# A transformer layer on one core: token load ahead of the weights, bursts three tiles wide, and attention quarters in reverse order

## The chip, the core and the metric

The kernel runs on one core of a Trainium2 chip. A core has five engines that run side by side, each with its own instruction stream: TensorE (PE, matrix products; its weight loads are listed as PEld), VectorE (DVE), ScalarE (ACT), GpSimd (POOL) and SyncE (SP), which here only issues DMA transfers. Engines wait for one another through semaphores. The metric is the device time of the whole program in microseconds; lower is better.

## The reference

One transformer layer over x of shape 8 x 512 x 128, float32. `_L0_attn_ref` is causal attention of 16 heads of 8 with rotary embedding and relative positions clipped to 32; `_L0_ffn_ref` is a mixture of eight experts, two chosen for each token.

```python
xn = _layernorm(x)
q, k, v = rope(xn @ w_q.T) / sqrt(8), rope(xn @ w_k.T), xn @ w_v.T     # 16 heads
scores = q.k + q.rel[clip(k - q, -32, 32)]      # causal
attn = softmax(scores)
ctx = attn @ v + einsum(attn, rel);  a = ctx @ w_o.T
P = softmax(xn @ Wg); top 2 of 8, renormalised
y = sum over the two experts e of P_e * (gelu(xn @ W1[e] + b1[e]) @ W2[e] + b2[e])
out = x + a + y
```

## The kernel before

**One list for all engines.** `schedule()` (L59) writes one list of items, and each engine walks the list and executes what is its own, in that order. So the order of items is the order on every engine, and a wait on one engine holds back all that is behind it there.

**Attention.** The work is cut into 16 units (`U`): unit u is batch u // 2 and one half of its heads. A unit has 24 tiles (`NK`). `tile(k)` (L42) gives a block j of 32 queries and which of two head groups it holds: tiles 0 to 7 are blocks 0 to 7 with both groups, tiles 8 to 23 are blocks 8 to 15 with one group each. A block sees 32 (j + 1) keys, so tiles grow through the unit from 32 to 512 keys. Four blocks make a quarter Q; `ENDS = [4, 8, 16, 24]` says after which tile a quarter ends. For each tile:

- "S": TensorE computes scores (`scores`, L958) into one of three PSUM buffers, and VectorE takes the row maximum (`reduce_max`, L768). The scores of a tile wait until the tile three earlier has been through Exp.
- "E": ScalarE's Exp with row sums into `P[Q % 2]` (L628). At the first tile of a quarter it waits until the near store of the quarter two earlier has landed, as that buffer is used again.
- "T": two tiles later VectorE transposes the probabilities into `PT[Q % 2]` (`transpose_probs`, L778).
- "NS": after a quarter's last Exp, SyncE stores the 64 columns by the diagonal to DRAM ("near store", 128 KB, L459). After the fourth it waits for all of them and loads them back skewed, as the band.
- "PV": five tiles after a quarter's end TensorE multiplies with the values (`values`, L979): 8, 16, 24 or 32 products for quarters 0 to 3.

In the next unit come the row sums ("RS", tile 6), GpSimd's spread of the values of a later unit ("VZ", tile 7), SyncE's loads of the unit after ("LS", tiles 8, 10 and 14: queries, keys, 1 MB of bias), VectorE's transposition of the band ("BD", tile 12), and the product with it and the row-sum product ("RV" and "rs", tile 14). In even units a side list gives one step per tile from tile 4 on: projections of the next batch, of which the rotary part runs on VectorE and GpSimd (`rotate`), then four "qr" products that need GpSimd's first rotated copy. The output product "o" follows; SyncE stores its result ("ZS") at tile 20.

**Experts.** In unit 0 VectorE routes all tokens in steps 0 to 5 ("RT", one per tile from tile 0; "tot0" is a product between steps 2 and 3). From position 8 on, GpSimd issues one of 64 scatters per tile ("SC"), which sort the tokens by expert into DRAM (`xg_d`). At position 76 SyncE loads the second weights of all experts, 2 MB ("W2"); at 77 it loads the first 512 sorted tokens ("FX 0"), GpSimd loads first weights of four blocks ("FL"), and TensorE turns the tokens at once ("fT0"). Both SyncE loads wait until the scatters have landed.

The expert work is 71 blocks of 128 tokens, four to a burst, so 18 bursts. Burst q starts at position 80 + 11 q (one later where that is tile 14). At the start stand three h products (`h`: tokens times first weights); then one score tile, then the next score tile, then the rest of the burst: Gelus on ScalarE, y products on TensorE, additions on VectorE, the next tokens' turn. The Exps of those two tiles come after the burst, so ScalarE changes its table to Gelu and back once per burst. The third h block's Gelu waits for the first y product, which frees its buffer. PSUM buffers of these products are used in turn, three of them.

```python
        if p - 1 in bursts:
            burst(bursts[p - 1])
        if p not in bursts:
            its.extend(late)
```

**The end.** From position 292 on, every 12 tiles ("XG") GpSimd gathers the expert results of one batch, and nine tiles later ("XC") VectorE adds them in eight instructions. For the last batch, the load of x ("XB"), XC, the row sums and the band of unit 15 stand behind the loop, in this order, then the row-sum product and the last output product.

## Time and profile before

| | us |
|---|---|
| median of 3 runs | 850.83 (848.03 to 852.11) |
| profiled execution | 849.17 |
| its span, first to last instruction | 847.4 |

```profile
PE 617.2 (73%) x10380; PEld 449.6 (53%) x10380; DVE 522.2 (62%) x1199; ACT 444.2 (52%) x1410; POOL 325.8 (38%) x311
...
PE   3485576763578877888778988887888697686663
DVE  2738687653266755656555555655555877787982
ACT  0212365443366566676476666667667545463640
```

The first line is busy time, share of the span and number of instructions. The strips are the span in 40 slices of 21 us; a digit is the busy share in tenths. Units 0 to 15 begin near 63, 115, 148, 196, 261, 317, 364, 425, 481, 540, 588, 643, 678, 719, 755 and 790 us. Position p is tile p mod 24 of unit p // 24. In a timeline row the columns are start, length, engine, line, operation, tile written and tiles read, count, and in brackets the idle time ahead of it and what ended it.

### The profile page before, as it was taken

The page shows a single profiled execution, that of the slowest core. Times are in us where ns is not written, and L with a number is a line of the kernel's source. Part 1 is how long each engine was busy: PE and PEld are TensorE (multiplying, and loading weights), DVE is VectorE, ACT ScalarE, POOL GpSimd, SP SyncE. Part 2 cuts the span into 40 slices and gives each one's busy share as a digit, 9 for nine tenths or more (in the row PEclk, how much of TensorE's full clock was granted, in tenths as well). Part 3 has the DMA queues.
Part 4 walks back from the last instruction along what each step waited for, and adds up shares of the span by engine and source line. Part 5 has one row for each costly group of instructions (what it writes and reads, how often), then busy time and mean ns, then how long its engine had stood idle before and what let it go on. Part 6 is the DMA issues. An engine that isn't in the chain of part 4 may idle for free. (4 is left out here: it accounts for less than half of the span.)

```text
span 847.4 us, 25575 instructions
## 1 busy us (share of the span) xinstructions
PE 617.2 (73%) x10380; PEld 449.6 (53%) x10380; DVE 522.2 (62%) x1199; ACT 444.2 (52%) x1410; POOL 325.8 (38%) x311
## 2 busy tenths in 40 slices
PE   3485576763578877888778988887888697686663
PEld 2372353452456565665656656666667455354442
DVE  2738687653266755656555555655555877787982
ACT  0212365443366566676476666667667545463640
POOL 1810777885011622126021243211440336555330
PEclk9857697877799999999999999999999889776876
DMA  7693248748585847964677468588775766879622
GB/s 226 245 347 108 73 130 219 172 124 230 168 180 136 220 115 214 206 156 128 148 222 190 119 145 170 139 226 179 175 186 147 159 135 176 218 160 225 152 64 50
DMA packets 206533, 143.62 MB, mean 169 GB/s; under 512 B 142992, under 2 KB 181008, under 8 KB 204112
## 3 DMA queue, kind: packets, MB, share of 16 engines
q1 hardware_dynamic: 194336, 103.62, 50.3%
q0 software_dynamic: 9776, 31.81, 13.6%
q10 hardware_dynamic: 2304, 6.55, 2.1%
q8 instruction: 83, 1.36, 0.7%
q14 instruction: 34, 0.28, 0.1%
HBM read 90.82 MB, written 53.28 MB: 170 GB/s over the span
## 5 line engine op out<-in xcount | busy, mean ns | idle before, releaser
L642 ACT ACTIVATE P<-S,nmax 128x160 f32<-128x160 f32 (+15 forms) x512 | 246.5, 486 | 282.3 <-DVE nmax L773 161.6
L794 DVE STREAM_TRANSPOSE PT<-P 128x320 f32<-128x320 f32 (+11 forms) x384 | 207.6, 541 | 13.5 <-ACT P L642 10.8
L968 PE MATMUL S<-kst,qst 72*32 72x32 bf16 (+15 forms) x2048 | 149.2, 311 | 90.0 <-ACT P L642 84.8
L976 PE MATMUL S<-bias_s,id_s 128*32 128x64 f32 (+1 forms) x3072 | 193.4, 328 | 4.7 <-issue 4.7
L773 DVE TENSOR_REDUCE nmax<-S 128x1 f32<-128x288 f32 (+7 forms) x256 | 140.3, 548 | 69.2 <-PE S L976 67.0
L559 POOL DMA_INDIRECT ffn<-in_w1x,widx x71 | 67.7, 954 | 261.3 <-DVE ffn L853 252.0
L968 PEld LDWEIGHTS S<-kst,qst 72*32 72x32 bf16 x2048 | 57.1, 102 | 185.3 <-ACT P L642 148.2
L976 PEld LDWEIGHTS S<-bias_s,id_s 128*32 128x32 f32 x3072 | 107.6, 122 | 15.9 <-issue 6.9
L621 ACT ACTIVATE ffn<-M,ffn 128x128 f32<-128x128 f32 x284 | 81.2, 369 | 41.4 <-PE M L949 37.6
L642 ACT ACTIVATION_READ_ACCUMULATOR P<-S,nmax 128x1 f32 x512 | 100.7, 197 | 0.0
L949 PE MATMUL M<-w_s,ffn 128*128 x568 | 76.9, 284 | 21.8 <-ACTq L624 21.8
L991 PE MATMUL CX<-PT,vz 128*32 128x128 f32 (+3 forms) x2560 | 88.8, 286 | 3.9 <-DVE PT L794 3.8
L776 DVE TENSOR_REDUCE nmax<-S 128x2 f32<-128x64 f32 (+7 forms) x128 | 56.2, 439 | 56.0 <-PE S L976 54.7
L991 PEld LDWEIGHTS CX<-PT,vz 128*32 128x32 f32 x2560 | 83.1, 126 | 9.1 <-DVE PT L794 4.6
L949 PEld LDWEIGHTS M<-w_s,ffn 128*128 128x128 f32 x568 | 68.6, 194 | 31.2 <-issue 31.2
L568 POOL DMA_INDIRECT ffn<-y_d,slot_i x64 | 62.3, 973 | 54.8 <-DVE ffn L884 38.3
L946 PE MATMUL M<-ffn 128*128 128x128 f32 x568 | 75.4, 286 | 6.7 <-ACTq L599 2.4
L946 PEld LDWEIGHTS M<-ffn 128*128 128x128 f32 x568 | 69.3, 198 | 15.0 <-issue 14.7
L552 POOL DMA_INDIRECT xg_d<-w_s,slot_i x64 | 62.2, 971 | 18.6 <-issue 18.3
L853 DVE TENSOR_TENSOR ffn<-M,ffn 128x128 f32<-128x128 f32 x71 | 20.7, 292 | 65.8 <-PE M L949 60.1
L936 PE MATMUL M<-relq_s,rot 128*32 128x128 f32 x1024 | 43.1, 317 | 24.3 <-issue 23.2
L514 POOL TENSOR_TENSOR rot<-rot_a,rot_b 128x512 f32<-128x512 f32 x16 | 20.4, 1273 | 97.9 <-DVEq L688 97.9
(122 smaller groups left out, 624.4 us busy)
## 6 DMA issues: line engine op xcount, KB each, us to landing
bias_s<-bias_d SPq DMA_DIRECT2D x64, 264.0 KB
near_d<-P SPq DMA_DIRECT2D x128, 128.0 KB
qst<-part_q SPq DMA_DIRECT2D x48, 192.0 KB
kst<-part_k SPq DMA_DIRECT2D x48, 192.0 KB
bias_d<-qr_s SPq DMA_DIRECT2D x16, 528.0 KB, 4.6
band<-near_d SPq DMA_DIRECT2D x64, 128.0 KB
xg_d<-band ACTq DMA_DIRECT2D x9, 512.0 KB, 8.3
ffn<-xg_d SPq DMA_DIRECT2D x18, 256.0 KB, 5.3
```

What stands on the lines that cost most here:

```text
L552: nc.gpsimd.indirect_dma_start(out=xg_d, out_offset=bass.IndirectOffsetOnAxis(ap=slot_i[:, k, t:t + 1], axis=0), in_=xn_all[:, t, :], in_o ...
L559: nc.gpsimd.indirect_dma_start(out=w1s[blk % NW][:, :], out_offset=None, in_=w1x, in_offset=bass.IndirectOffsetOnAxis(ap=widx[:, blk:blk + ...
L568: nc.gpsimd.indirect_dma_start(out=gat[k][:, t, :], out_offset=None, in_=y_d, in_offset=bass.IndirectOffsetOnAxis(ap=slot_i[:, k, NI * b + ...
L621: nc.scalar.activation(hT[n % 2][:, f, :], m[:, 128 * f:128 * f + 128], ACT.Gelu, bias=w1s[n % NW][:, F + f:F + f + 1]).then_inc(gelu_done, 1)
L642: ins = nc.scalar.activation(P[Q % 2][:, base:base + n], S[s % NS][:, 256 * o:256 * o + n], ACT.Exp, bias=nmax[:, s % NS, g:g + 1], accum_ ...
L773: nc.vector.tensor_reduce(nmax[:, s % NS, gs_[0]:gs_[0] + 1], S[s % NS][:, 0:n], axis=AX.X, op=ALU.max, negate=True).then_inc(s_reduced, 1)
L794: nc.vector.transpose(dst, src).then_inc(t_done, 1)
L946: last = mm(part(f), w1s[n % NW][:, 128 * f:128 * f + 128], xgT[n // 4 % 2][:, 128 * (n % 4):128 * (n % 4) + 128], start=True, stop=True)
L949: last = mm(part(0), hT[n % 2][:, f, :], w2_s[:, bass.ds(regs["w"][n % 4] + D * f, D)], start=(f == 0), stop=(f == FC - 1))
L968: mm(m[C * a:C * a + C, 256 * o:256 * o + n], qst[i][0:KS, 2 * a + g, C * j:C * j + C], kst[i][0:KS, 2 * a + g, 0:n], start=(o == 0), stop ...
L976: last = mm(dst, id_s[:, C * a:C * a + C], near, start=False, stop=True, skip_group_check=True)
L991: last = mm(CX[hb][r0:r0 + C, 128 * Q + lo:128 * Q + 128], vz[u % 2][:, kb, g, :], PT[Q % 2][:, g, kb, lo:128], start=(Q == 0 and kb < 2), ...
```

## The change

- `ORDER = [3, 2, 1, 0]` and `ENDS = [8, 16, 20, 24]`: a unit works quarter 3 first (tiles 0 to 7, one group each), then quarter 2 (8 to 15), quarter 1 (16 to 19) and quarter 0 (20 to 23). Within a quarter blocks still ascend. `quarter(k)` gives place and quarter; buffers and waits follow it.
- A burst spans three tiles: the scores of three tiles come ahead of the rest of the burst, and the three Exps after it. Bursts start every 12 positions from 80, so at tiles 8 and 20 of units 3 to 11.
- FX 0 is issued at position 74, ahead of W2 and the FL loads; fT0 comes at 79. Routing steps 3, 4 and 5 move from positions 3, 4, 5 to 6, 7, 8, the scatters' first from 8 to 10.
- XG starts at 298 with a step of 10. The last batch's XB and XC join that rhythm (positions 368 and 377), and unit 15's row sums come right after its last transposition.

```diff
@@ -32,18 +32,25 @@
 JP = JG + 1
 NW = 4
 LV = 3
-FFN_AT, FFN_STEP = 3 * NK + 8, 11
-XC_AT, XC_STEP = 12 * NK + 4, 12
+ORDER = [3, 2, 1, 0]
+ENDS = [8, 16, 20, 24]
+FFN_AT, FFN_STEP = 3 * NK + 8, 12
+XC_AT, XC_STEP = 12 * NK + 10, 10
 BS = 4
 POOL_SET = 1
 WQ = [384, 512]
 
 
+def quarter(k):
+
+    i = [k < e for e in ENDS].index(True)
+    return i, ORDER[i]
+
+
 def tile(k):
-    return (k, [0, 1]) if k < 8 else (8 + (k - 8) // 2, [(k - 8) % 2])
-
-
-ENDS = [4, 8, 16, 24]
+    i, Q = quarter(k)
+    n = k - (ENDS[i - 1] if i else 0)
+    return (4 * Q + n, [0, 1]) if Q < 2 else (4 * Q + n // 2, [n % 2])
 
 
 def split(name):
@@ -110,11 +117,11 @@
         its.extend([("LB", c), ("M", f"xT{c}"), ("D", f"xT{c}"), ("GT", c)] + zeros[c - 1:c])
         if c == 3:
             its.extend([("LX", 1), ("LS", 3), ("LS", 4), ("LS", 5)])
-    route = {i: i for i in range(6)}
+    route = {0: 0, 1: 1, 2: 2, 6: 3, 7: 4, 8: 5}
     bursts = {}
     for q in range((NBLK + BS - 1) // BS):
         p = FFN_AT + FFN_STEP * q
-        bursts[p + (p % NK == 14)] = q
+        bursts[p + (2 if p % NK == 13 else 1 if p % NK == 14 else 0)] = q
     last = NK * U
     late = []
     for p in range(last + LT + LV + 1):
@@ -124,9 +131,9 @@
         if p < last:
             its.append(("S", u, k))
             late.append(("E", u, k))
-        if p - 1 in bursts:
-            burst(bursts[p - 1])
-        if p not in bursts:
+        if p - 2 in bursts:
+            burst(bursts[p - 2])
+        if p not in bursts and p - 1 not in bursts:
             its.extend(late)
             for x, u_, k_ in late:
                 for Q in range(4):
@@ -135,6 +142,8 @@
             late = []
         if LT <= p < last + LT:
             its.append(("T", *divmod(p - LT, NK)))
+        if p == last + LT:
+            its.append(("RS", U - 1))
         if p >= LT + LV:
             u_, k_ = divmod(p - LT - LV, NK)
             if k_ + 1 in ENDS:
@@ -167,23 +176,23 @@
             if route[p] == 3:
                 both("tot0")
             its.append(("RT", route[p]))
-        if 8 <= p < 8 + 2 * NT:
-            its.append(("SC", p - 8))
-        if p == FFN_AT - 4:
-            its.append(("W2",))
-        if p == FFN_AT - 3:
-            its.extend([("FX", 0)] + [("FL", i) for i in range(NW)])
+        if 10 <= p < 10 + 2 * NT:
+            its.append(("SC", p - 10))
+        if p == FFN_AT - 6:
+            its.extend([("FX", 0), ("W2",)] + [("FL", i) for i in range(NW)])
+        if p == FFN_AT - 1:
             both("fT0")
             its.append(("FX", 1))
         if p - 4 in bursts and BS * bursts[p - 4] % 4 == 4 - BS and (BS * bursts[p - 4]) // 4 + 2 < NQ:
             its.append(("FX", (BS * bursts[p - 4]) // 4 + 2))
         if p >= XC_AT and (p - XC_AT) % XC_STEP == 0 and (p - XC_AT) // XC_STEP < B:
-            its.append(("XG", (p - XC_AT) // XC_STEP))
-        if p - 9 >= XC_AT and (p - 9 - XC_AT) % XC_STEP == 0 and (p - 9 - XC_AT) // XC_STEP < B - 1:
+            b = (p - XC_AT) // XC_STEP
+            its.extend(([("XB", b)] if b == B - 1 else []) + [("XG", b)])
+        if p - 9 >= XC_AT and (p - 9 - XC_AT) % XC_STEP == 0 and (p - 9 - XC_AT) // XC_STEP < B:
             its.append(("XC", (p - 9 - XC_AT) // XC_STEP))
-        if p not in bursts:
+        if p not in bursts and p - 1 not in bursts:
             step()
-    its.extend([("XB", B - 1), ("XC", B - 1), ("RS", U - 1), ("BD", U - 1), ("RV", U - 1)])
+    its.extend([("BD", U - 1), ("RV", U - 1)])
     both(f"rs{U - 1}", f"o{B - 1}")
     return its
 
@@ -457,10 +466,11 @@
                     after(sp, xgT_ready, q)
                     sp.dma_start(xg_s, xg_d.rearrange("(q i p) d -> q p i d", i=4, p=128)[q]).then_inc(xg_in, 16)
                 elif x_[0] == "NS":
-                    u, Q = x_[1:]
+                    u, at = x_[1:]
+                    Q = ORDER[at]
                     w, pitch = WQ[Q % 2], JG * WIN + R
-                    sp.wait_ge(s_exped, NK * u + ENDS[Q])
-                    if Q == 0:
+                    sp.wait_ge(s_exped, NK * u + ENDS[at])
+                    if at == 0:
                         after(sp, band_in, 64 * (u - 1))
                     if u == 0 and Q == 0:
                         sp.wait_ge(pool_set, 2)
@@ -469,7 +479,7 @@
                         src = bass.AP(p_.tensor, p_.offset + g * w + 4 * Q * C, [[C + 8 * w, 128], [2 * w + C, 4], [1, WIN]])
                         dst = bass.AP(n_.tensor, n_.offset + (8 * Q + g) * WIN, [[pitch, 128], [2 * WIN, 4], [1, WIN]])
                         sp.dma_start(dst, src).then_inc(near_out[Q % 2], 16)
-                    if Q == 3:
+                    if at == 3:
                         for i in range(2):
                             sp.wait_ge(near_out[i], 64 * (u + 1))
                         after(sp, bandT_ready, u)
@@ -628,8 +638,8 @@
                 elif x_[0] == "E":
                     u, k = x_[1:]
                     j, gs = tile(k)
-                    s, n, Q = NK * u + k, C * (j + 1), j // 4
-                    w = 4 * u + Q
+                    s, n, (at, Q) = NK * u + k, C * (j + 1), quarter(k)
+                    w = 4 * u + at
                     if k == 0:
                         after(act, rs_ready, u - 1)
                     if k == 0 or k in ENDS:
@@ -777,12 +787,12 @@
 
             def transpose_probs(u, k):
                 j, gs_ = tile(k)
-                s, Q = NK * u + k, j // 4
-                w, kbs = 4 * u + Q, 2 * WQ[Q % 2] // 64
+                s, (at, Q) = NK * u + k, quarter(k)
+                w, kbs = 4 * u + at, 2 * WQ[Q % 2] // 64
                 dve.wait_ge(s_exped, s + 1)
                 if k == 0 or k in ENDS:
                     after(dve, pv_done, w - 1)
-                    if w == 1:
+                    if u == 0 and Q == (1 if ORDER[0] == 0 else 3):
                         dve.wait_ge(gate_filled, B)
                         for c in range(1, B):
                             dve.wait_ge(xnT_out[c], 16)
@@ -976,10 +986,11 @@
                     last = mm(dst, id_s[:, C * a:C * a + C], near, start=False, stop=True, skip_group_check=True)
                 last.then_inc(s_filled, 1)
 
-            def values(u, Q):
+            def values(u, at):
                 b, hb = divmod(u, 2)
-                pe.wait_ge(t_done, NK * u + ENDS[Q])
-                if Q == 0:
+                Q = ORDER[at]
+                pe.wait_ge(t_done, NK * u + ENDS[at])
+                if at == 0:
                     pe.wait_ge(v_ready, u + 1)
                     after(pe, cx_free, u - 1)
                     if u == 1:
@@ -989,7 +1000,7 @@
                     for g in range(2):
                         r0 = C * (2 * (kb % 2) + g)
                         last = mm(CX[hb][r0:r0 + C, 128 * Q + lo:128 * Q + 128], vz[u % 2][:, kb, g, :], PT[Q % 2][:, g, kb, lo:128],
-                                  start=(Q == 0 and kb < 2), stop=False, skip_group_check=True)
+                                  start=(at == 0 and kb < 2), stop=False, skip_group_check=True)
                 last.then_inc(pv_done, 1)
 
             def relative(u):
```

## Rows read from the trace of the kernel before

**Rows 1.** Busy time by stretch: us, PE, PEld, DVE, ACT, POOL, clock, DMA share, GB/s.
```profile
148.20:196.20 48.00, 33.63 (x646) 21.96 (x644) 29.31 (x61) 21.30 (x71) 39.69 (x39) 0.82 0.58 146
...
225.30:642.50 417.20, 342.44 (x5512) 262.25 (x5502) 242.61 (x514) 268.49 (x814) 124.65 (x114) 0.97 0.69 168
```

**Rows 2.** Costliest groups of the page: busy, mean ns of one, idle before them.
```profile
L794 DVE STREAM_TRANSPOSE PT<-P 128x320 f32<-128x320 f32 (+11 forms) x384 | 207.6, 541 | 13.5 <-ACT P L642 10.8
...
L773 DVE TENSOR_REDUCE nmax<-S 128x1 f32<-128x288 f32 (+7 forms) x256 | 140.3, 548 | 69.2 <-PE S L976 67.0
```

**Rows 3.** Who waited for whom: us in total, times, longest.
```profile
ACT P L642 <- DMA near_d<-P: 26.7, 10, 5.6
...
PE M L943 <- DMA ffn<-xg_d: 17.4, 1, 17.4
```

**Rows 4.** Timeline of SyncE's queue around the first tokens: start us, us, instruction.
```profile
203.28 3.49 SPq L396 DMA_DIRECT2D bias_d<-qr_s  x2
...
209.18 0.52 SPq L434 DMA_DIRECT2D w_s<-in_w  x1
209.74 0.45 SPq L458 DMA_DIRECT2D ffn<-xg_d  x1
```

**Rows 5.** Timeline of TensorE and ScalarE there: first tokens turned, first gelu.
```profile
218.48 1.11 PE L943 MATMUL M<-id_s,ffn 128*128 128x128 f32 x4 [17.36 <-DMA ffn<-xg_d]
...
225.84 1.14 ACT L621 ACTIVATE ffn<-M,ffn 128x128 f32<-128x128 f32 x4
```

**Rows 6.** DMA issues of the page: count, KB each, median us to landing.
```profile
bias_s<-bias_d SPq DMA_DIRECT2D x64, 264.0 KB
...
ffn<-xg_d SPq DMA_DIRECT2D x18, 256.0 KB, 5.3
```

**Rows 7.** Timeline of VectorE and GpSimd: routing's last instruction, first and last scatter.
```profile
86.18 0.18 DVE L766 TENSOR_SCALAR be_i<-ffn 1x72 int32<-1x72 f32 x1
...
95.17 1.20 POOL L552 DMA_INDIRECT xg_d<-w_s,slot_i  x1 [0.18 <-issue]
...
197.24 0.96 POOL L552 DMA_INDIRECT xg_d<-w_s,slot_i  x1 [0.30 <-issue]
```

**Rows 8.** Timeline of ScalarE in the burst at 470 us: its two table loads.
```profile
470.38 1.28 ACT L621 ACT_TABLE_LOAD   x1
...
478.33 1.28 ACT L642 ACT_TABLE_LOAD   x1
```

**Rows 9.** Timeline of ScalarE in the longest burst, at 391 us.
```profile
390.73 1.28 ACT L621 ACT_TABLE_LOAD   x1
...
396.44 1.14 ACT L621 ACTIVATE ffn<-M,ffn 128x128 f32<-128x128 f32 x4 [1.82 <-PE M L949]
...
400.38 1.28 ACT L642 ACT_TABLE_LOAD   x1
```

**Rows 10.** Timeline of TensorE and VectorE in that burst.
```profile
472.08 0.42 PE L968 MATMUL S<-kst,qst 72*32 72x512 bf16 x4
...
473.11 1.15 PE L949 MATMUL M<-w_s,ffn 128*128 x8 [0.37 <-ACTq L624]
...
480.80 0.68 DVE L794 STREAM_TRANSPOSE PT<-P 128x480 f32<-128x480 f32 x1
```

**Rows 11.** Timeline of TensorE and VectorE at the start of unit 1.
```profile
117.77 1.77 PE L991 MATMUL CX<-PT,vz 128*32 128x128 f32 x62
...
120.31 0.56 DVE L776 TENSOR_REDUCE nmax<-S 128x2 f32<-128x384 f32 x1 [1.50 <-PE S L976]
```

**Rows 12.** Timeline of ScalarE in unit 1: the longest wait for a store of probabilities.
```profile
130.63 0.50 ACT L642 ACTIVATE P<-S,nmax 128x288 f32<-128x288 f32 x1 [5.62 <-DMA near_d<-P]
```

**Rows 13.** Timeline of the end: the last batch's tokens, row sums, band.
```profile
831.13 2.19 DVE L884 SCALAR_TENSOR_TENSOR xb<-ffn,pw,xb 128x128 f32<-128x128 f32 x8 [7.37 <-DMA xb<-in_x]
...
834.48 1.24 DVE L812 STREAM_TRANSPOSE bandT<-band 128x1024 f32<-128x1024 f32 x1
```

**Rows 14.** DMA share from 822 to 836 us, 40 slices of 0.35 us.
```profile
DMA  0000098930001699999999992000000000000000
```

## The prediction

> **What bounds the kernel now.** I read busy time by stretch first, then the list of waits, then the timeline at each place the change touches. Each row named is the one to look at.
>
> No engine is full. From unit 3's first feed-forward burst to unit 11 (417.2 us) TensorE is busy 342, ScalarE 268, VectorE 243 us [rows 1]. That is an average of two states. Between bursts VectorE sets the pace: a score tile costs it one maximum and one transposition, 0.548 + 0.541 = 1.09 us [rows 2]. In a burst it is ScalarE's chain of two table loads and sixteen Gelus, and VectorE mostly idles. Ahead of that stretch there is one hole: TensorE waits 17.4 us for the first tokens [rows 3]. Before the hole GpSimd sets the pace: it issues the 64 scatters and is busy 39.7 of 48.0 us in unit 2 [rows 1]. The end is a chain of small steps.
>
> **(a) First tokens ahead of weights.** SyncE issues the 2 MB of second weights at 209.18 and the tokens behind them at 209.74 [rows 4]; TensorE turns the tokens at 218.48, so they took 8.7 us [rows 5], where the median of the 18 such loads is 5.3 [rows 6]. SyncE reached them late as well: a bias store (203.28, 3.49 us) and a near store stood ahead [rows 4]. After, the load stands six tiles ahead of the first burst instead of three, so that near store is behind it, and the weights are behind too.
> What it can't pass is the last scatter, at 197.24 + 0.96 = 198.2 [rows 7]. The scatters begin at 95.17, held by a GpSimd rotation, though routing ended at 86.4 [rows 7]. After, routing steps 3 to 5 come three tiles later, among big tiles: by the pace above 3 x 1.09, the extra size of the tiles, and two rotary products cost some 9 us, so routing ends near 95. The rotation is done by then, so the scatters start about where they did. Two of them fewer stand ahead of each rotation, but GpSimd now waits some 2 us for one. I put the last scatter at 201, 3 us later. Add 2.5 us for it to land (an estimate, half the 5.3 us of a token load [rows 6]): tokens issued at 203.5 and loaded in 3.5 to 5.3 us arrive at 207 to 209. From there the first Gelu is some 4 us away (turn 1.11 [rows 5], copy and first product as before), so 212 to 213 against 225.84 [rows 5]. Term: -12 us. Bounds: -17 (scatter not later, and landing at once) to -5 (SyncE held until 207 by the bias store, and a load as slow as 8.7). What units 0 to 2 gain otherwise doesn't add to this: GpSimd's scatters are late whatever the tiles do.
> GpSimd's queue issues the first four expert loads right behind the last scatter, so they run beside the tokens; the load of before had the 2 MB ahead of it besides, and doesn't show the two alone. The Trainium skill ("DMA: Bandwidth & Descriptors", section "Queues, rings and completion order") says that a DMA engine takes turns between the queues that have work, packet by packet. By that rule the tokens run at half speed beside the expert loads, at most 10.6 us for 5.3 (an estimate), and (a) would be -7; by the row's 5.3 it is -12. The median was itself taken beside other queues, so I stay with the row.
>
> **(b) Three tiles in a burst.** 18 bursts, as before. In the burst at 470.38 ScalarE's two loads span 470.38 to 478.33 + 1.28, 9.23 us [rows 8]; that is the shortest full one, the longest takes 10.93 [rows 9], and the 17 with four blocks average 9.7. Before, the third tile's products come after the last y product, and the transposition of the tile ahead of the burst runs only after it (480.80 [rows 10]). After, one more maximum and that transposition lie inside the burst, where VectorE idles: 1.09 us less afterwards, 18 x 1.09 = 19.6.
> The price: the third tile's products stand ahead of product y0, which lets the third Gelu go. One tile costs TensorE 0.42 us; in the burst at 470 it idles 0.37 us ahead of y0 [rows 10], so there it costs 0.1 us. Where TensorE is late already (1.82 us of waiting in the longest [rows 9]) it costs the full 0.42. Bursts now start at tiles 8 and 20 of each unit. At 20 the values product of the second quarter (three quarters of 1.77 us [rows 11], so 1.3) also falls between the three. I take 0.3 us for the nine at tile 8 and 0.75 for the nine at 20: 9.5 in all. Term: -10. Bounds: -19 (no longer chain) to +1 (0.42 and 1.7 in full).
>
> **(c) Quarters from last to first.** The work is the same 24 tiles. What moves is the values product of the largest quarter, 64 passes, 1.77 us, which now lands among small tiles and makes VectorE idle 1.50 us [rows 11]. The same stall, 1.49 to 1.62 us, stands at tile 5 in units 4, 5, 7, 8, 9 and 11, with 2.60 in unit 12; units 1 to 3 have it too, but there (a) decides. After, this product falls at tile 12, among tiles that cost VectorE 1.09 us and TensorE less than half of it, and the next one (1.3 us) at tile 20, inside a burst. Saved 6 x 1.55 + 2.6 = 12; I give back a third, as tile 12 to 14 also holds the band's turn and the row-sum product. Term: -8; bounds -13 to +4.
>
> **(d) Waits for near stores.** ScalarE waits 26.7 us for them in 10 waits [rows 3]; the longest, 5.62 [rows 12], and one of 1.9 lie ahead of burst 0 and count under (a), leaving 19, of which VectorE, some tiles ahead, feels perhaps 14. After, tile 8 needs a store from eight tiles back instead of four; tile 20 needs one from tile 15, and tile 0 one from tile 19. In units 3 to 11 a burst covers both. In units 12 to 14 they are open. The store of tile 15 is issued behind the bias load of tile 14, four of 264 KB [rows 6]; at 168 GB/s [rows 1] that is 6.3 us, and if the store waits as the tokens did behind the weights, it lands some 9 us after tile 14, while tile 20 is due after 6 x 1.09 = 6.5. With 1 us at tile 0 that makes about 4 us a unit, 12 in all. Term: -2. Bounds: -11 (no queueing behind the bias load) to +12 (the even units too, where the z store holds SyncE ahead of the last near store).
>
> **(e) The end.** The last batch's x lands at 831.1, its eight products end at 833.3, then come the row sums, then the band's transposition at 834.48 [rows 13]. Traffic of the band and of that x ends near 830.7 [rows 14], so with x, products and row sums done before, the band starts about 4 us sooner. The eight products (2.19 us [rows 13]) move into unit 15, where VectorE sets the pace, and are paid there. Term: -2; bounds -4 to +1. Gathers at a step of ten tiles instead of twelve still have nine tiles each, 11 to 13 us, against ten for GpSimd: nothing.
>
> **Sum.** The profiled execution took 849.17 us (span 847.4). 849.17 - 12 - 10 - 8 - 2 - 2 = 815.2. The median of the runs before is 850.83, 1.7 us above; so 816.8, forecast as 816. All bounds at their good end give 785, at their bad end 863.
>
> **Rivals.**
> 1. *The tokens come early and the rest is a trade* (a and e, with b and c eaten by TensorE, which is busy 342 of 417 us [rows 1]): 849.2 - 12 - 2 = 835, range 827 to 845. For it: TensorE is already late in the longest bursts [rows 9]. Against: it idles ahead of y0 in the shortest [rows 10].
> 2. *The tokens don't come earlier.* Routing later by more than GpSimd's rotation hides pushes the last scatter to 207 or beyond, and (a) shrinks to 2: 825. For: scatters fill GpSimd [rows 1, 7]. Against: routing had 8.8 us of slack there.
> 3. *VectorE keeps its pace all through*: b, c and d near their good ends with (a) as forecast, 849.2 - 12 - 17 - 12 - 7 - 3 = 798. For: between bursts it is the only full engine. Against: TensorE would have to do 342 us of work in some 380.
> 4. *Slower: the chain of the burst stretches.* With three tiles and a values product ahead of y0, the third Gelu waits on TensorE in all bursts. Without (b), the gains are 24 us, so it decides from a net loss of 24/18 = 1.3 us a burst, that is 1.3 + 1.09 = 2.4 us of added chain. The worst now stands 1.7 us above the shortest [rows 8, 9]; 0.42 + 1.3 on top of that would be 3.4. At 3.4 in all: 849.2 - 24 + 18 x 2.3 = 867; at 2.8, 856. For: the products at tile 20. Against: ahead of y0 TensorE idles in the burst at 470 us [rows 10].
>
> **How the numbers follow.** Chances: forecast 0.52 (own range 802 to 829), rival 1 0.22, rival 2 0.08, rival 3 0.11, rival 4 0.07. The range 794 to 840 leaves out rival 4, the upper quarter of rival 1 and a third of rival 3. About 0.5% (4.3 us) is what a measurement of this kernel can tell from no change. Faster: all but rival 4 and the tail of rival 1, 0.88. Same: 0.05. Slower: 0.07.
>
> **What would show it.** (a) TensorE's wait at the first token turn falls from 17.4 to 8 us or less, and the first Gelu stands near 212. (b) After a burst three Exps run without a wait, VectorE's transposition of the tile ahead stands inside the burst, and the two table loads span 9.3 to 10.5 us. (c) No 1.5 us idle of VectorE at tile 5; none over 1 us at tile 13. (d) Waits for near stores at tiles 20 and 0 in units 12 to 14 alone. (e) Row sums ahead of the band's landing. The forecast is wrong if the last scatter is later than 207, if the mean burst is over 11 us, or if near waits exceed 35 us.

## The result, and the profile after

The changed kernel takes 836.68 us (median of five runs, 833.57 to 844.14); in the same series the kernel before took 848.1. The ratio is 0.986, with a 95% interval of 0.982 to 0.989. An unaltered copy run again (e1 below) gave 0.985 [0.981, 0.989]. The forecast was 816: the gain is some 12 us by the ratio where 35 were foretold. 836.68 lies within the range, and next to rival 1's 835. One of e4's eight runs below fell into a slower state of the chip and is left out of its numbers.

The profiled execution of the changed kernel is the slowest of its five (844.14 us, span 842.3), so rows are set against 849.17 of before: 5 us between them. The timeline splits the time up to the issue of the last store into five parts. "Bursts" is the sum over the 18 bursts from ScalarE's first table load to the end of its second (the first burst counted from 1.29 us ahead of its first Gelu, the length of a load); "rest" is what is left from there to unit 12's first maximum.

| kernel | first Gelu at | bursts | rest | units 12 to 15 | after the last maximum |
|---|---|---|---|---|---|
| before | 225.8 | 170.9 | 282.9 | 143.0 | 23.7 |
| changed | 219.5 | 194.6 | 258.1 | 149.9 | 19.3 |
| difference | -6.4 | +23.7 | -24.8 | +6.9 | -4.4 |

The gain between the bursts and the loss inside them cancel. That is the result in one line.

**The first tokens.** Timeline of the changed kernel, SyncE (SPq) and GpSimd (POOL), then TensorE and ScalarE: start us, us, instruction, in brackets the idle time before it and what ended it.

```profile
100.13 1.20 POOL L562 DMA_INDIRECT xg_d<-w_s,slot_i  x1 [6.84 <-DVE be_i L776]
...
198.33 0.99 SPq L481 DMA_DIRECT2D near_d<-P  x2
...
202.56 0.96 POOL L562 DMA_INDIRECT xg_d<-w_s,slot_i  x1 [0.30 <-issue]
202.94 2.62 SPq L490 DMA_DIRECT2D band<-near_d  x4
...
205.66 2.50 SPq L405 DMA_DIRECT2D bias_d<-qr_s  x2
...
208.21 0.88 SPq L467 DMA_DIRECT2D ffn<-xg_d  x1
...
209.18 1.08 SPq L443 DMA_DIRECT2D w_s<-in_w  x1
...
215.44 1.12 PE L953 MATMUL M<-id_s,ffn 128*128 128x128 f32 x4 [12.08 <-DMA ffn<-xg_d]
...
219.46 0.88 ACT L631 ACTIVATE ffn<-M,ffn 128x128 f32<-128x128 f32 x3 [9.33 <-PE M L956]
```

Against [rows 4, 5 and 7]: the scatters start 5 us later and now wait for the routing itself (be_i, at 99.6, where the prediction had 95); the last one is issued at 202.56 instead of 197.24. SyncE is still not free then. The band and the bias store hold it until 208.2, so the tokens leave 1.5 us earlier than before, not 6. They take 7.2 us instead of 8.7.

**Three tiles in a burst.** Busy time by stretch in the changed kernel, for [rows 1]: the stretch, its length, then busy time and count for TensorE, its weight loads, VectorE, ScalarE and GpSimd, granted clock, DMA share, GB/s.

```profile
146.97:196.97 50.00, 34.58 (x695) 24.51 (x699) 29.34 (x61) 22.53 (x79) 41.38 (x40) 0.84 0.56 141
219.00:625.80 406.80, 336.91 (x5470) 259.68 (x5473) 235.16 (x508) 259.98 (x808) 121.62 (x111) 0.96 0.72 168
```

Groups of its page (busy, mean ns of one, idle before them) and its token load (KB, us to landing), for [rows 2 and 6]:

```profile
L804 DVE STREAM_TRANSPOSE PT<-P 128x512 f32<-128x512 f32 (+11 forms) x384 | 207.4, 540 | 16.5 <-ACT P L652 12.0
...
L783 DVE TENSOR_REDUCE nmax<-S 128x1 f32<-128x416 f32 (+7 forms) x256 | 140.1, 547 | 58.8 <-PE S L986 57.2
...
ffn<-xg_d SPq DMA_DIRECT2D x18, 256.0 KB, 7.0
```

Its waits (us, times, longest), for [rows 3]:

```profile
ACT P L652 <- DMA near_d<-P: 15.7, 3, 6.9
...
PE M L953 <- DMA ffn<-xg_d: 12.1, 1, 12.1
```

A score tile costs VectorE what it did. Near stores are waited for 3 times instead of 10. TensorE is now busy 83% of the stretch that was 82% before, so it isn't full either. The bursts show where the time is. Timeline of ScalarE in the changed kernel: the two loads of a burst at tile 20 (unit 7), with a line of TensorE between, then those of a burst at tile 8 (unit 8).

```profile
450.27 1.28 ACT L631 ACT_TABLE_LOAD   x1
...
456.50 0.62 PE L986 MATMUL S<-bias_s,id_s 128*32 128x128 f32 x2 [2.72 <-issue]
...
463.32 1.28 ACT L652 ACT_TABLE_LOAD   x1 [0.18 <-ACT ffn L631]
...
478.16 1.28 ACT L631 ACT_TABLE_LOAD   x1 [0.18 <-ACT vT_s L607]
...
486.42 1.28 ACT L652 ACT_TABLE_LOAD   x1 [0.18 <-ACT ffn L631]
```

At tile 8 a burst takes 9.3 to 9.6 us (the very first 11.5), like the short ones of before [rows 8]. At tile 20 four take 10.4 to 11.3 and four 14.0 to 14.6; the one shown takes 14.33. In it TensorE stops for 2.72 us in the middle of a group of matmuls, for no semaphore ("issue"). The mean of the 17 full bursts is 11.0 us, which the prediction had named as the point where it fails.

**What the stops are.** The page counts the queue that brings code:

```profile
q8 instruction: 83, 1.36, 0.7%
```

83 transfers, 1.36 MB: 16.4 KB each. The page of the kernel before has the same line, and one group of matmuls with idle time put down to "issue":

```profile
q8 instruction: 83, 1.36, 0.7%
...
L976 PE MATMUL S<-bias_s,id_s 128*32 128x64 f32 (+1 forms) x3072 | 193.4, 328 | 4.7 <-issue 4.7
```

Beside its 10380 matmuls and as many weight loads, the trace of each kernel has 570 records of TensorE's sequencer: 21330 in all, 257 to a block. With these counted and 256 to a block, the difference below stays level from the first transfer to the last. Worked out from the trace, for transfer i (from 0): when it began, and in parentheses how many TensorE instructions, the sequencer's included, had started by then, less 256 i.

```
transfer   changed         e1              e3              e10
18         245.6 (449)     246.0 (449)     239.1 (208)     245.0 (269)
41         454.1 (449)     455.3 (449)     445.3 (360)     449.0 (336)
58         612.0 (449)     608.5 (449)     594.5 (244)     597.7 (263)
median     (239)           (233)           (232)           (235)
```

In none of the 18 traces here (of 17 kernels) does any of the 83 transfers exceed 449, and where one stands at 449, TensorE has stopped (245.6, 454.1, 556.2 and 612.0 in the changed kernel, 414.1 in the one before). Other stops, of 1.6 to 3.5 us, stand just behind a transfer that began at 403 to 446. So in those stops TensorE had run out of code because the next block came late. The four of the changed kernel last 11.7 us together. What the DMA engines moved from 453 to 457 us:

```profile
DMA packets 1765, 0.49 MB, mean 123 GB/s; under 512 B 1759, under 2 KB 1759, under 8 KB 1759
```

By their size most of these are the near stores that SyncE issued at 450.28, with the last five packets of the bias load (8448 bytes each, from 444.9 to 453.4 us) ahead of them and one block of code among them. A bias load is nearby nearly every time: 23 transfers stand at 449 in the 18 traces, and 22 of them began while its packets were moving, or at most 1.4 us after the last.

**Units 12 to 15, and the end.** TensorE's wait ahead of the qr product of unit 12, first before, then changed; and the end of the changed kernel for [rows 13].

```profile
703.49 1.81 PE L936 MATMUL M<-relq_s,rot 128*32 128x128 f32 x32 [3.32 <-issue]
```

```profile
699.46 0.87 PE L946 MATMUL M<-relq_s,rot 128*32 128x128 f32 x12 [7.71 <-issue]
...
814.53 2.15 DVE L894 SCALAR_TENSOR_TENSOR xb<-ffn,pw,xb 128x128 f32<-128x128 f32 x8
...
822.76 0.21 DVE L810 STREAM_TRANSPOSE rinvT<-rinv 128x32 f32<-128x32 f32 x1
...
829.30 1.25 DVE L822 STREAM_TRANSPOSE bandT<-band 128x1024 f32<-128x1024 f32 x1 [5.61 <-DMA band<-near_d]
```

The rotation that feeds the product could start at 690.9, when VectorE's part is done; GpSimd starts it at 698.08, behind the eight gathers of the first batch (688.34 to 698.06), which stood 6 tiles earlier before. At the end the eight products and the row sums are done before the band lands, and the band is all that is waited for.

### The profile page after: what moved, and what is told of

Its sections match the earlier page's. It is cut to its first block and busy times, and to the rows that moved or that the text cites. A ratio compares the mean times of both kernels' runs of the same rounds, so it can differ in the third digit from the quotient of the medians.

```text
span 842.3 us, 25574 instructions
## 1 busy us (share of the span) xinstructions
PE 615.4 (73%) x10380; PEld 452.4 (54%) x10380; DVE 522.3 (62%) x1199; ACT 444.3 (53%) x1410; POOL 325.5 (39%) x311
## 3 DMA queue, kind: packets, MB, share of 16 engines
q8 instruction: 83, 1.36, 0.7%
## 5 line engine op out<-in xcount | busy, mean ns | idle before, releaser
L652 ACT ACTIVATE P<-S,nmax 128x288 f32<-128x288 f32 (+15 forms) x512 | 246.1, 486 | 243.1 <-DVE nmax L783 180.3
L978 PE MATMUL S<-kst,qst 72*32 72x416 bf16 (+15 forms) x2048 | 147.6, 305 | 102.7 <-ACT P L652 102.0
L804 DVE STREAM_TRANSPOSE PT<-P 128x512 f32<-128x512 f32 (+11 forms) x384 | 207.4, 540 | 16.5 <-ACT P L652 12.0
L986 PE MATMUL S<-bias_s,id_s 128*32 128x64 f32 (+1 forms) x3072 | 190.4, 327 | 10.6 <-issue 10.6
L783 DVE TENSOR_REDUCE nmax<-S 128x1 f32<-128x416 f32 (+7 forms) x256 | 140.1, 547 | 58.8 <-PE S L986 57.2
L978 PEld LDWEIGHTS S<-kst,qst 72*32 72x32 bf16 x2048 | 61.4, 102 | 192.4 <-ACT P L652 170.5
L786 DVE TENSOR_REDUCE nmax<-S 128x2 f32<-128x320 f32 (+7 forms) x128 | 56.0, 438 | 81.4 <-PE S L986 79.8
L956 PE MATMUL M<-ffn 128*128 128x128 f32 x568 | 83.2, 305 | 10.8 <-DVE rot_a L692 4.3
L956 PEld LDWEIGHTS M<-ffn 128*128 128x128 f32 x568 | 76.8, 216 | 20.4 <-issue 20.1
L959 PE MATMUL M<-w_s,ffn 128*128 x568 | 78.0, 287 | 11.8 <-ACTq L634 11.5
L946 PE MATMUL M<-relq_s,rot 128*32 128x128 f32 x1024 | 37.8, 292 | 25.4 <-issue 23.5
L555 POOL TENSOR_TENSOR vz<-v_s,head_s 128x1024 f32<-128x1024 f32 x16 | 30.3, 1896 | 61.7 <-PE CX L1002 61.6
## 6 DMA issues: line engine op xcount, KB each, us to landing
xg_d<-band ACTq DMA_DIRECT2D x9, 512.0 KB, 11.7
```

What stands on the lines that cost most here:

```text
L652: ins = nc.scalar.activation(P[Q % 2][:, base:base + n], S[s % NS][:, 256 * o:256 * o + n], ACT.Exp, bias=nmax[:, s % NS, g:g + 1], accum_ ...
L783: nc.vector.tensor_reduce(nmax[:, s % NS, gs_[0]:gs_[0] + 1], S[s % NS][:, 0:n], axis=AX.X, op=ALU.max, negate=True).then_inc(s_reduced, 1)
L804: nc.vector.transpose(dst, src).then_inc(t_done, 1)
L956: last = mm(part(f), w1s[n % NW][:, 128 * f:128 * f + 128], xgT[n // 4 % 2][:, 128 * (n % 4):128 * (n % 4) + 128], start=True, stop=True)
L959: last = mm(part(0), hT[n % 2][:, f, :], w2_s[:, bass.ds(regs["w"][n % 4] + D * f, D)], start=(f == 0), stop=(f == FC - 1))
L978: mm(m[C * a:C * a + C, 256 * o:256 * o + n], qst[i][0:KS, 2 * a + g, C * j:C * j + C], kst[i][0:KS, 2 * a + g, 0:n], start=(o == 0), stop ...
```

## The experiments

All are timed against the kernel before in five rounds. The table has the ratio with its interval and the five parts of each profiled execution; single executions of one kernel differ by some us, so a column is read only where it moves by more than 3.

| run | us | ratio | first Gelu | bursts | rest | 12 to 15 | end |
|---|---|---|---|---|---|---|---|
| e1 | 835.9 | 0.985 [0.981, 0.989] | 218.7 | 194.3 | 256.6 | 147.5 | 19.5 |
| e2 | 826.8 | 0.975 [0.972, 0.978] | 217.2 | 173.4 | 263.8 | 149.6 | 17.4 |
| e3 | 827.7 | 0.976 [0.973, 0.980] | 218.7 | 181.8 | 256.9 | 148.0 | 19.0 |
| e4 | 841.0 | 0.991 [0.988, 0.995] | 219.8 | 184.7 | 267.7 | 149.6 | 19.3 |
| e5 | 823.5 | 0.970 [0.967, 0.973] | 219.9 | 172.5 | 263.7 | 152.0 | 19.2 |
| e6 | 837.7 | 0.985 [0.982, 0.988] | 220.4 | 198.1 | 257.0 | 148.4 | 19.1 |
| e7 | 840.4 | 0.988 [0.984, 0.993] | 222.4 | 193.2 | 257.2 | 148.6 | 19.3 |
| e8 | 835.7 | 0.983 [0.980, 0.987] | 214.8 | 182.9 | 264.4 | 148.6 | 19.7 |
| e9 | 832.1 | 0.981 [0.978, 0.985] | 209.3 | 172.8 | 274.2 | 153.7 | 19.5 |
| e10 | 833.7 | 0.984 [0.980, 0.989] | 221.6 | 178.6 | 258.5 | 151.4 | 19.0 |
| e11 | 839.0 | 0.990 [0.986, 0.993] | 217.8 | 177.5 | 280.9 | 137.4 | 23.7 |
| e12 | 819.9 | 0.967 [0.963, 0.971] | 219.8 | 171.8 | 263.4 | 145.8 | 17.6 |
| e13 | 835.5 | 0.986 [0.983, 0.990] | 219.2 | 189.1 | 256.8 | 146.7 | 19.0 |
| e14 | 819.7 | 0.967 [0.964, 0.970] | 219.1 | 173.7 | 265.3 | 145.5 | 17.2 |
| e15 | 827.5 | 0.977 [0.974, 0.979] | 214.1 | 181.4 | 269.3 | 143.6 | 19.6 |
| e16 | 854.8 | 1.008 [1.005, 1.011] | 231.1 | 175.2 | 279.8 | 143.3 | 23.7 |

### What the bursts lost: e1 to e5

e1 is the changed kernel unaltered, to see whether the stops stay where they are.

> The changed kernel, unaltered, once more. Its first profiled execution had nine bursts at tile 20 whose two table loads span 10.4 to 14.6 us, and in four of them (and once at tile 21 of unit 14) TensorE stops for 2 to 3 us in the middle of a score tile's products without a wait. Theory A (TensorE runs out of instructions there, because the next block of them is loaded late): the number of such stops differs between executions, between 0 and 6, and the time goes with it, about 2.5 to 3 us for each; 832 to 844 us. Theory B (the stops belong to the order of work, as bank or buffer waits that the profile doesn't show): the same five stops at the same places, and a span within 1 us of 842.

Three of the four places in bursts repeat (transfers 18, 41 and 58 above), the fourth doesn't: unit 9 has none now, unit 5 has one of 2.5 us. The bursts' sum is the same. So most stops keep their place, but the order of the code alone doesn't decide where they fall; neither theory holds whole.

e2:

```diff
-LV = 3
+LV = 5
```

> LV 5 instead of 3: every values product two tiles later, so that of the second quarter falls behind the burst at tile 20 instead of between its three score tiles; nothing else. Theory A: 96 fewer TensorE instructions ahead of y0, so the bursts at tile 20 come down from a mean of 12.5 us to 9.6 to 10.2 and the stops there go: 9 x 2.5 = 22 us less in the burst chain, some 6 us given back later where the product is then late: about 820. Theory B (the third score tile alone makes the chain late): the bursts stay above 11.5 and the time within 4 us of the changed kernel's.

e3:

```diff
-        if u and k in (8, 10, 14) and u < U - 1:
-            its.append(("LS", 3 * (u + 1) + (8, 10, 14).index(k)))
+        if u and k in (8, 10, 3) and u < U - 1:
+            its.append(("LS", 3 * (u + 1) + (8, 10, 3).index(k)))
```

> The 1 MB bias load of the next unit is issued at tile 3 instead of tile 14, so it is over when the burst at tile 20 starts; nothing else. Theory A in the form that the block of instructions is late because the DMA engines are busy with that load: the stops at tiles 20 to 22 go, bursts there span 10.4 to 10.8, waits for near stores at tile 20 to 22 of units 1, 13 and 14 go as well: 837 - 12 to -18 = 819 to 825. Theory A in the form that the dense run of instructions alone outruns the loads, whatever the traffic: stops remain, only the near waits go: 830 to 834.

Either edit alone gains 8 to 9 us, less than its theory A had (820 for e2, 819 to 825 for e3). e3 leaves the values product in the burst and takes the stops away: no transfer stands above 420, and the bursts' sum falls by 12.8. What is left over the kernel before, 181.8 - 170.9 = 10.9, is close to the 9.5 that the prediction had for three tiles. e2 takes the product out of the burst; its sum falls by 21, and 6 of that comes back in the rest. No stop for code is left in its bursts, though the bias load is as late as before; one of 3.45 us stands ahead of the second. Timeline of e2, the burst at tile 20 of unit 7 that took 14.33 us in the changed kernel: 9.29 us.

```profile
445.34 1.28 ACT L631 ACT_TABLE_LOAD   x1
...
453.35 1.28 ACT L652 ACT_TABLE_LOAD   x1 [0.18 <-ACT ffn L631]
```

e4 has two tiles in a burst again, and keeps the rest of the change:

```diff
-        bursts[p + (2 if p % NK == 13 else 1 if p % NK == 14 else 0)] = q
+        bursts[p + (p % NK == 14)] = q
...
-        if p - 2 in bursts:
-            burst(bursts[p - 2])
-        if p not in bursts and p - 1 not in bursts:
+        if p - 1 in bursts:
+            burst(bursts[p - 1])
+        if p not in bursts:
...
-        if p not in bursts and p - 1 not in bursts:
+        if p not in bursts:
             step()
```

> The third score tile of a burst undone: bursts of two tiles as before, at tiles 8 and 20, all else as changed. If the third tile gains VectorE 1.09 us a burst and costs the chain 0.3 to 0.75: 5 to 12 us slower than the changed kernel, 842 to 849. If it costs more than it gains (bursts at tile 20 too long because of it): 5 to 15 us faster, 822 to 832. The bursts at tile 20 shorten by 0.45 us of the third tile in any case, more where a stop goes with it.

By the medians the third tile is worth 5 us net (841.0 against 835.9, with intervals that overlap); by the rows of e1 it is 11 less in the rest and 10 more in the bursts, stops included, so 1 to 2. More than that is not shown.

e5 is e2 and e3 together.

> The changed kernel with both edits: the values product five tiles after its last transposition, and the last bias load of a unit at tile 3 instead of 14. Theory A (the bursts at tile 20 lose time to two things, the values product inside the chain and code that TensorE gets late while the bias load fills the queues): each edit alone took out most of the stops, so the gains overlap in part; bursts at tile 20 of 9.3 to 10.5 us, chains from 194 down to 170 to 175 us, the rest of the stretch at 257 to 262, the time 819 to 824. Theory B (either edit only shifts the order by a hair, and the stops go for that): no better than one alone, 825 to 829.

The bursts are as short as with e2 (172.5), the time 823.5. The two edits overlap: 8.2 + 9.1 apart, 12.4 together. With neither stops nor the values product in them, bursts of three tiles take 1.6 us more in all than those of two before, and e3's 181.8 puts 9.3 on the values product at tile 20.

### Is it the traffic? e10

e10 adds to e3, at tile 14 of units 1 to 14, a copy as large as the bias load that was there:

```diff
+        if k == 14 and u and u < U - 1:
+            its.append(("DU", u))
...
+                elif x_[0] == "DU":
+                    for a in range(A):
+                        after(sp, dummy_in, 16 * A * (x_[1] - 1))
+                        sp.dma_start(dummy_s[C * a:C * a + C], w2[C * a:C * a + C, :WIN * JP]).then_inc(dummy_in, 16)
```

> The kernel of e3 (bias load at tile 3) with a copy that nobody waits for added at tile 14 of units 1 to 14: 1.06 MB from the weights to a scratch in DRAM, by SP in four transfers of 8 KB rows, as the bias load was. Theory A (the stops of TensorE at tile 20 come from what stands in the DMA queues then, not from a wait of the bias load or its place in SP's order): the stops return, in most bursts at tile 20, some 2 to 3.5 us each; the time 833 to 840. Theory B (the bias load's wait or its place made the stops): no stops, 826 to 830.

Theory A falls in this form, though the time lies in its range: one transfer reaches 449 (337.1 us), none at tile 20, and the bursts are no longer than in e3. The 6 us that the copy costs stand elsewhere (first Gelu 3 later, units 12 to 15 longer by 3). So a copy of that size in DRAM doesn't keep the code back as the bias load into SBUF does. It was a lighter load too: its 8448-byte packets took some 0.35 us each, those of the bias load at tile 14 of the changed kernel 0.6 to 0.7. So traffic isn't ruled out. Shown is that moving the bias load removes the stops from the bursts, not by what it delays the code.

### The order of the quarters: e8 and e9

e8 is the changed kernel with the old order, e9 the same with both edits of e5:

```diff
-ORDER = [3, 2, 1, 0]
-ENDS = [8, 16, 20, 24]
+ORDER = [0, 1, 2, 3]
+ENDS = [4, 8, 16, 24]
```

> The changed kernel with the quarters of a unit worked from the first queries to the last again (ORDER 0 to 3, ENDS 4, 8, 16, 24). Theory A (the reversed order gave about 8 us in the units, 4 at the end): outside the bursts 8 us more, the end 4 us more, near waits again about 25 us in total, the time 846 to 850, as before the change. Theory B (the order gave nothing beside the end, the gain outside the bursts is the third tile's): 838 to 841.

> The changed kernel with the quarters as before (ORDER 0 to 3), the values product five tiles late and the bias load at tile 3: run e5 with the order taken back. Theory A (the reversed order by itself is worth 6 to 8 us outside the bursts and costs 5 in unit 0, and what else it cost were the late code blocks at tile 20, which both edits remove): chains 172 to 176 us, the rest 262 to 270, first Gelu at 214 to 216, the time 821 to 827, within 3 us of e5. Theory B (the reversed order is worth its 8 us and more at the end once the bursts are free): 830 to 835.

Who waited for the near stores, in e8 and then in e5 (reversed, with both edits):

```profile
ACT P L652 <- DMA near_d<-P: 38.3, 14, 6.7
```

```profile
ACT P L652 <- DMA near_d<-P: 8.3, 3, 4.5
```

Within the change, the reversed order gains nothing: 835.7 without it, 835.9 with it. Both theories of e8 miss. Theory A's 8 us in the units are there (the rest is 6 to 8 us shorter with the reversed order), its 4 at the end are not, and on the other side the bursts are 11.7 longer (the old order has no transfer at 449) and the first Gelu comes 4 to 5 later. With the bursts mended, the order is worth 8.6 us (832.1 in e9 against 823.5 in e5): theory B's range, not "within 3 us". The rest gains 10.5, and the bursts lose nothing. The two profiled executions don't carry the whole of it, since the first Gelu stands 10.6 earlier in e9; that of e5 is the slowest of its six runs, at 830.1.

### The tokens: e7, e11, e13 to e15

e7 has the routing of before in the changed kernel:

```diff
-    route = {0: 0, 1: 1, 2: 2, 6: 3, 7: 4, 8: 5}
+    route = {i: i for i in range(6)}
...
-        if 10 <= p < 10 + 2 * NT:
-            its.append(("SC", p - 10))
+        if 8 <= p < 8 + 2 * NT:
+            its.append(("SC", p - 8))
```

> The changed kernel with the routing steps back at tiles 0 to 5 and the scatters from tile 8, as before the change. Theory A (the scatter is no longer what holds the tokens: SP's queue is, behind the near store, the band and the bias of unit 3): last scatter again near 197 us, first Gelu still at 218 to 220, the time within 2 us of the changed kernel's 836. Theory B (the routing's later end holds the tokens): first Gelu at 213 to 216, the time 830 to 833.

First Gelu at 222.4, none earlier, with the last scatter at 202.99 as in the changed kernel, and unit 0 takes 57.6 us instead of 53.5: the later routing isn't what holds the tokens. The time, 840.4, is above theory A's. e11 is the kernel before with the tokens' part alone:

```diff
-        if p == FFN_AT - 4:
-            its.append(("W2",))
-        if p == FFN_AT - 3:
-            its.extend([("FX", 0)] + [("FL", i) for i in range(NW)])
+        if p == FFN_AT - 6:
+            its.extend([("FX", 0), ("W2",)] + [("FL", i) for i in range(NW)])
+        if p == FFN_AT - 1:
             both("fT0")
```

> The kernel before with one part of the change alone: tokens ahead of the weights on SP, two tiles earlier, the first transposition two tiles later (routing and scatters at their places of before). Theory A (SP's queue lets the tokens go at about 202 instead of 209, and the load takes 7 us beside the weights): first Gelu at 217 to 220 against 225.8, units 12 to 15 and the end as before, the time 840 to 843. Theory B (the earlier start is paid back, since the bursts fall on other tiles): 846 to 849.

The first Gelu comes 8.0 us earlier, and the ratio 0.990 [0.986, 0.993] is a gain of that size. It isn't the tokens' alone: the bursts are 6.6 us longer, the rest and units 12 to 15 shorter by 2.0 and 5.6. Its first tokens, SyncE and TensorE:

```profile
207.80 0.92 SPq L457 DMA_DIRECT2D ffn<-xg_d  x1
208.81 1.22 SPq L433 DMA_DIRECT2D w_s<-in_w  x1
...
213.78 1.12 PE L942 MATMUL M<-id_s,ffn 128*128 128x128 f32 x4 [9.98 <-DMA ffn<-xg_d]
```

In e8 and e9 the first Gelu had come at 214.8 and 209.3. e13 to e15 ask whether the order in unit 0 is why. e13 gives the changed kernel's unit 0 the order 1, 0, 3, 2 (the probabilities' two buffers alternate, so an order of the same parity); e14 does that to e12; e15 uses 0, 1, 2, 3 in unit 0 and 2, 3, 0, 1 in the others:

```diff
+def order(u):
+    return [3, 2, 1, 0] if u else [1, 0, 3, 2]
+
+
+def ends(u):
+    return [8, 16, 20, 24] if u else [4, 8, 16, 24]
...
-    i = [k < e for e in ENDS].index(True)
-    return i, ORDER[i]
+    i = [k < e for e in ends(u)].index(True)
+    return i, order(u)[i]
```

> The changed kernel with another order of quarters in unit 0 alone (1, 0, 3, 2: the narrow tiles first; all other units from the last queries to the first). Theory A (the reversed order costs unit 0 some 5 us, since its widest tiles stand where the routing's steps share VectorE, and that is the half of the tokens' gain that went missing): unit 0 in 47 to 49 us instead of 52 to 54, first Gelu at 213 to 216, the time 829 to 833. Theory B (SP's queue and the load alone hold the tokens): unit 0 shorter or not, first Gelu at 218 to 220, 835 to 838.

> The kernel of e12 with unit 0's quarters in the order 1, 0, 3, 2. Theory A: first Gelu at 213 to 216 as in e13, the rest as in e12, the time 813 to 817. Theory B: as e12, 818 to 822.

> The kernel of e12 with the quarters in the order 0, 1, 2, 3 in unit 0 and 2, 3, 0, 1 in the others, so that unit 0 also begins in the probabilities' buffer that the prologue doesn't store from (its first transposition waited 3.5 us for that store in e12). Theory A: unit 0 some 2 us shorter than in e14, first Gelu at 210 to 215, the units as in e12, the time 810 to 816. Theory B (the wait for the store only moves to the next quarter, and the other order in the units costs near waits): 817 to 824.

Theory A of e13 falls: unit 0 takes 54 us with narrow tiles first, and 53 in e14. In e15 it takes 48, as in e8 and e9, and the first Gelu comes at 214.1. Up to the end of unit 0, e14 and e15 differ in the buffer that it begins with. The odd one is still being stored from by the prologue, which e13 shows at its first transposition:

```profile
74.49 0.51 DVE L810 STREAM_TRANSPOSE PT<-P 128x320 f32<-128x320 f32 x1 [2.89 <-DMA xnT_d<-PT]
```

So starting with an odd quarter costs the tokens some 5 us, of which the wait shown is 2.9. e15 as a whole is worse than e12 all the same (827.5, above both theories' ranges): with 2, 3, 0, 1 the bursts are 10 us and the rest 6 us longer.

### The gathers, and the best version: e6 and e12

e6 is the changed kernel, and e12 is e5, each with this edit:

```diff
-XC_AT, XC_STEP = 12 * NK + 10, 10
+XC_AT, XC_STEP = 12 * NK + 4, 11
```

> The changed kernel with the last gathers of the tokens begun six tiles earlier (XC_AT 12*NK+4, one block every 11 tiles). Theory A (the qr product of unit 12 waits 7.7 us because GpSimd's rotation stands behind the first gathers): the wait at unit 12 tile 15 falls to about 3.3 us, as in the kernel before; units 12 to 15 take 142 to 144 us instead of 147 to 150; the time 831 to 833. Theory B (the product waits on GpSimd for other work, or the gathers meet the next rotation in unit 14): the wait stays or shows up again elsewhere, 835 to 838.

> The kernel of e5 with the last gathers begun six tiles earlier too (XC_AT 12*NK+4, a block every 11 tiles). Theory A (unit 12's wait for the qr product goes from 6 to 3 us, and with the bias load early the near stores of units 13 and 14 don't take it back as in e6): units 12 to 15 in 144 to 147 us instead of 152, the time 816 to 820. Theory B (the gathers' waits only move): 822 to 826.

TensorE's wait ahead of that product in e12:

```profile
678.60 1.34 PE L946 MATMUL M<-relq_s,rot 128*32 128x128 f32 x32 [2.46 <-issue]
```

In e6 the wait goes down to 3.1 us, and nothing is won: theory B's time, for another reason. Two stops for code stand in units 12 and 13 that the changed kernel doesn't have, 2.4 us in the middle of the qr products (a transfer at 446, 703.5 us) and 2.7 (at 449, 746.1). Near stores in units 13 and 14 take 5.5 and 4.0, against 4.5 and 4.3. With the bias load early neither stop is there, and e12 has units 12 to 15 in 145.8 instead of 152. At 819.9 us (e14: 819.7) it is the fastest here, 3.3% under the kernel before by its ratio, and some 2% under the changed one.

### Is the late bias load a fault of the kernel before? e16

e16 is e3's edit on the kernel before.

> The kernel before with the bias load at tile 3 alone. Theory A (the early load pays only where a burst stands at tile 20 behind it; the bursts of before fall on other tiles, and its trace has one stop of 4.7 us): 843 to 848. Theory B (the late bias load costs every unit something): 836 to 842.

It is slower, 1.008 [1.005, 1.011]; both theories miss. Bursts (4.3 longer) and rest (3.1 shorter) nearly cancel, so there is little for the edit to mend there. The loss stands ahead of the first burst: SyncE reaches the first tokens, which in that kernel come behind the moved load, at 213.58 instead of 209.74, and the first Gelu comes at 231.1.

## Why the prediction was wrong, point by point

**(b) Three tiles: the step that failed.** The price of the bursts was put at 9.5 us and came out at 23.7; of the 29 us between the sum (815.2) and the profiled execution (844.1), 14 stand here. The runs tell its parts apart, taken off one after the other: 12.8 us go with the stops for code (e3), which no term held; 9.3 with the values product at tile 20 (e5 against e3), where nine times 0.45, some 4, was put; and 1.6 are left for the third tile, where eighteen times 0.3, some 5, was put. So the last two are right in sum and not in their shares. The row for the stops was there: one of 4.73 us (411.99 to 416.72) in the trace of before, put down to "issue", and a line of the page for the code queue. No sentence of the prediction deals with either. The gain was nearly right in sum: outside the bursts 24.8 us went, where (b) and (c) together foretold 27.6. With the old order (e8) 18.5 of it are there, against (b)'s 19.6; under the reversed order e4 gives the third tile only 10 to 11. The end of the stop of before, which lay between two bursts, and the new places of the bursts are in these figures too, so how much is the third tile's own is not shown.

The Trainium skill ("Runtime: NRT & Kernel Launch", section "Instruction fetch mechanics") says that code is streamed in 16 KiB blocks of 256 instructions on a DMA queue of the engine's own, and that the fetch is hidden by the rate at which instructions issue. The trace agrees on the blocks (16.4 KB each) and not on the hiding: four stops in the changed kernel stand on a fetch that came late.

**(a) Tokens first: half.** -6.4 instead of -12 (the prediction's own 212 to 213 against 225.84 would be -13 to -14). The last scatter was near the forecast (202.6 against 201). SyncE was the miss: tokens left at 208.2, not 203.5, since the near store of unit 2 ended later and band and bias store were behind it; and the load took 7.2 us, not 3.5 to 5.3. My bad bound, -5, was this very case. The Trainium skill's rule that queues take turns ("DMA: Bandwidth & Descriptors", section "Queues, rings and completion order") had made it -7, with a load of up to 10.6; the load of 7.2 lies between the row and the rule. 5 us of the miss are (c)'s, by its odd quarter at the start of unit 0: with an even one the first Gelu stands at 214.1 to 214.8, 11 to 12 earlier than before (209.3 in e9). So the sentence that the pace of units 0 to 2 doesn't matter to the tokens was wrong: in e15 SyncE issues them at 202.34.

**(c) Quarters reversed: right in size, cancelled in place.** VectorE's idle at tile 5 is gone in units 4 to 12. The rest is 6 to 8 us shorter than with the old order (10.5 in e5 against e9), as forecast. Not foreseen: the order brings the stops at tile 20 and costs unit 0 its 5 us.

**(d) Near stores.** 15.7 us in 3 waits: at the quarter of tile 20 in units 13 and 14, where 12 to 14 were foretold, and one in unit 1. That is 11 us less waiting; what it is worth to VectorE was not measured.

**Gathers, put at nothing.** Units 12 to 15 became 6.9 us longer. 4.4 of it is the wait for the qr product, by block 0's gathers ahead of a rotation on GpSimd's queue; beside it VectorE waits for gathers, 2.2 and 3.0 us.

**(e) The end.** 4.4 us shorter, as worked out (4); the 2 to be paid for it in unit 15 were not measured by themselves.

Rival 1's time came true by luck, not by its reason: TensorE isn't full, it lacked code, and (a) gave half of what that rival has. Two small slips of the working change nothing: the bad bounds add up to 862 and not 863, and (b)'s bad bound to about 0 and not +1. Summed by rows: 849.17 - 6.4 - 24.8 + 23.7 + 6.9 - 4.4 = 844.2, the profiled execution's 844.14.

## What to carry to other kernels

Idle time put down to "issue" in the middle of a group of matmuls is worth a look at the code queue: set its transfers against the instructions started, and see whether some stand at a ceiling. When work is packed denser into a chain, look at what the DMA queues carry at that moment, code included, and try moving large loads that have slack. A bound of one's own that names a concrete row (SyncE held by the bias store) deserves to be weighed as the value.

## What the runs showed of the hardware that I had not expected

- When transfer i of code began, TensorE never had started more than 256 i + 449 recorded instructions, its sequencer's included, in 18 traces; at 449 it stands still, 2.4 to 4.7 us each time. In 22 of 23 such cases packets of a bias load were moving or had just ended; the one without is in e14, at 240.5 us.
- A DRAM copy of 1.06 MB in the place of the bias load of that size (264 KB x 4 into SBUF) didn't bring the stops back. What makes the one hold up code and the other not stays open; the copy's packets took about half the time each. The near store that the reversed order issues at tile 20 doesn't make the stops alone, since e3 has it too; whether it is part of them was not tried.
